# Attention and expert kernel on eight cores: the tables that order each engine's work, written anew

### Which function is being tuned?

```python
x = conv_attn(x)      # group norm; q, k, v = nin(h, w, b); softmax(q k / 8) v over 1024 tokens; nin(wo); x + h
t = to_tokens(x)      # 16 images x 1024 tokens x 64 channels
t = t + causal_attn(layernorm(t), Wq, Wk, Wv)
t = t + experts(layernorm(t), gate_w, gate_b, weight1, weight2)

# experts: softmax over the tokens, the 8 best tokens of each of 32 experts
logits = einsum('bsd,ed->bse', x, gate_w) + gate_b
probs = softmax(logits, axis=1)
vals, idx = top_k(probs.transpose(0, 2, 1), 8)
pooled = einsum('bked,bke->bed', gathered, topv)
h = gelu(pooled @ weight1);  out = h @ weight2
outputs = zeros.at[idx].add(out * topv)
```

### What was edited?

Only tables change. Most values items are issued some slots later (`VALUE_SLOTS`); the four items of the first causal phase all come after that phase's last scores. Pieces of the maxima, additions of row sums (and which engine does them), bias, output copies and sides get other slots. Norm tiles are dealt out otherwise between VectorE, ScalarE (`ACT_NORMS`) and GpSimd (`POOL_NORMS`). Of the dummy matmuls, `FILL` falls from 14 at slot 53 and 16 at slot 1012 to 5 at slot 44, and `WARM` has 8 more ahead of the last gate logits, 4 more at the turn and 4 fewer ahead of the last sums. Everything that computes is the same.

```diff
 SIDES = {
-    ("p1.low0", 1): 0, ("p1.low1", 1): 0, ("p1.proj2", 1): 49, ("w", 1): 50, ("w", 0): 54, ("p1.proj3", 1): 54,
-    ("m1b", 0): 56, ("r1b", 0): 57, ("m1a", 1): 208, ("r1a", 1): 244, ("m1b", 1): 250, ("r1b", 1): 250,
-    ("f1.rs", 0): 274, ("f1.out", 0): 274, ("l1.stat", 0): 340, ("l1.norm", 0): 369, ("p2.tr", 0): 417,
-    ("p2.qa", 0): 449, ("p2.qb", 0): 450, ("m2a", 0): 500, ("r2a", 0): 500, ("f1.rs", 1): 508, ("f1.out", 1): 508,
-    ("l1.stat", 1): 564, ("m2b", 0): 608, ("r2b", 0): 610, ("l1.norm", 1): 610, ("p2.tr", 1): 641,
-    ("p2.qa", 1): 673, ("p2.qb", 1): 674, ("f2.rs0", 0): 710, ("m2a", 1): 740, ("r2a", 1): 740, ("f2.out0", 0): 740,
-    ("f2.rs1", 0): 785, ("l2.stat0", 0): 794, ("m2b", 1): 833, ("l2.norm0", 0): 833, ("r2b", 1): 834,
-    ("f2.out1", 0): 834, ("l2.stat1", 0): 882, ("moe.tr0", 0): 882, ("moe.lg0", 0): 898, ("l2.norm1", 0): 898,
-    ("f2.rs0", 1): 913, ("moe.tr1", 0): 929, ("f2.out0", 1): 929, ("l2.stat0", 1): 975, ("moe.lg1", 0): 977,
-    ("f2.rs1", 1): 983, ("l2.norm0", 1): 983, ("f2.out1", 1): 986, ("l2.stat1", 1): 1000, ("moe.tr0", 1): 1000,
-    ("moe.lg0", 1): 1000, ("l2.norm1", 1): 1015, ("moe.tr1", 1): 1015, ("moe.lg1", 1): 1015,
+    ("p1.low0", 1): 13, ("p1.low1", 1): 28, ("w", 1): 28, ("p1.proj2", 1): 48, ("w", 0): 50, ("m1b", 0): 54,
+    ("p1.proj3", 1): 55, ("r1b", 0): 60, ("m1a", 1): 174, ("r1a", 1): 244, ("m1b", 1): 257, ("r1b", 1): 257, ("f1.rs",
+    0): 272, ("f1.out", 0): 273, ("l1.stat", 0): 326, ("l1.norm", 0): 369, ("p2.tr", 0): 417, ("p2.qa", 0): 445,
+    ("p2.qb", 0): 449, ("m2a", 0): 499, ("r2a", 0): 502, ("f1.rs", 1): 506, ("f1.out", 1): 506, ("l1.stat", 1): 518,
+    ("m2b", 0): 607, ("l1.norm", 1): 618, ("r2b", 0): 623, ("p2.tr", 1): 640, ("p2.qa", 1): 673, ("p2.qb", 1): 678,
+    ("f2.rs0", 0): 708, ("m2a", 1): 719, ("r2a", 1): 743, ("f2.out0", 0): 743, ("l2.stat0", 0): 760, ("f2.rs1",
+    0): 785, ("l2.norm0", 0): 812, ("m2b", 1): 829, ("r2b", 1): 831, ("f2.out1", 0): 831, ("l2.stat1", 0): 878,
+    ("moe.tr0", 0): 881, ("l2.norm1", 0): 891, ("moe.lg0", 0): 919, ("f2.rs0", 1): 920, ("moe.tr1", 0): 920,
+    ("f2.out0", 1): 920, ("l2.stat0", 1): 944, ("moe.lg1", 0): 978, ("f2.rs1", 1): 983, ("l2.norm0", 1): 984,
+    ("f2.out1", 1): 990, ("moe.tr0", 1): 990, ("moe.lg0", 1): 990, ("moe.tr1", 1): 990, ("moe.lg1", 1): 1007,
+    ("l2.stat1", 1): 1007, ("l2.norm1", 1): 1015,
 }
 
-
 LATER = {
-    "pe": {("p1.proj2", 1): 1, ("w", 1): 2, ("w", 0): 1, ("p1.proj3", 1): 2, ("r1b", 0): 3, ("r1b", 1): -3,
-            ("f1.out", 0): -1, ("p2.qb", 0): 2, ("r2a", 0): 3, ("f1.out", 1): -2, ("p2.qa", 1): 16,
-            ("p2.qb", 1): 31, ("r2a", 1): 4, ("f2.out0", 0): -28, ("f2.out1", 0): -1, ("moe.tr0", 0): -1,
-            ("moe.tr1", 0): 1, ("f2.out0", 1): -32, ("moe.tr0", 1): -11, ("moe.lg0", 1): -8, ("moe.tr1", 1): -20,
-            ("moe.lg1", 1): -17},
-    "act": {("p1.proj3", 1): -4, ("r2a", 0): -2, ("r2a", 1): -2, ("l2.norm0", 0): -16, ("moe.tr0", 0): -1,
-            ("l2.norm1", 0): -1, ("l2.norm0", 1): -3, ("moe.tr0", 1): -17, ("moe.lg0", 1): -14,
-            ("moe.tr1", 1): -26, ("moe.lg1", 1): -23},
-    "dve": {("p1.proj2", 1): 2, ("p1.proj3", 1): 103, ("r1a", 1): 3, ("r1b", 1): 9, ("f1.rs", 0): 17,
-            ("f1.out", 0): 38, ("l1.norm", 0): 22, ("p2.tr", 0): 27, ("p2.qa", 0): 1, ("p2.qb", 0): 30,
-            ("f1.out", 1): 4, ("r2b", 0): 5, ("l1.norm", 1): 21, ("p2.tr", 1): 33, ("p2.qa", 1): 32,
-            ("p2.qb", 1): 32, ("f2.out0", 0): 7, ("f2.rs1", 0): 27, ("l2.norm0", 0): 2, ("r2b", 1): 14,
-            ("f2.out1", 0): 26, ("l2.norm1", 0): 13, ("f2.rs0", 1): 14, ("f2.out0", 1): 27, ("f2.rs1", 1): 6,
-            ("l2.norm0", 1): 9, ("f2.out1", 1): 8, ("moe.lg0", 1): 20, ("l2.norm1", 1): 1, ("moe.lg1", 1): 26},
-    "pool": {("l1.stat", 0): 25, ("l1.norm", 0): 17, ("l1.stat", 1): 46, ("l1.norm", 1): 19, ("l2.stat0", 0): 21,
-            ("l2.norm0", 0): 1, ("l2.stat1", 0): 18, ("l2.stat0", 1): 9, ("l2.norm0", 1): 7, ("l2.stat1", 1): 9},
+    "pe": {
+        ("p1.proj2", 1): 2, ("w", 1): 6, ("r1b", 0): 3, ("r1b", 1): -9, ("f1.rs", 0): 6, ("r2a", 0): 2, ("f1.rs", 1):
+        1, ("f1.out", 1): -1, ("p2.qa", 1): 20, ("p2.qb", 1): 27, ("f2.rs0", 0): 2, ("r2a", 1): 5, ("f2.out0", 0):
+        -28, ("f2.rs1", 0): 4, ("f2.out1", 0): -16, ("moe.tr0", 0): 1, ("moe.tr1", 0): 25, ("f2.out0", 1): -22,
+        ("moe.tr0", 1): 1, ("moe.lg0", 1): 2, ("moe.tr1", 1): 2,
+    },
+    "act": {
+        ("p1.proj3", 1): 2, ("r1b", 1): -2, ("l1.norm", 0): 32, ("p2.tr", 0): 7, ("p2.qa", 0): 5, ("p2.qb", 0): 25,
+        ("p2.tr", 1): 1, ("r2b", 1): 3, ("moe.tr1", 0): -3, ("moe.tr0", 1): -6, ("moe.lg0", 1): -4, ("moe.tr1", 1):
+        -3,
+    },
+    "dve": {
+        ("p1.proj2", 1): 3, ("p1.proj3", 1): 112, ("r1a", 1): 8, ("f1.out", 0): 28, ("l1.stat", 0): 15, ("l1.norm",
+        0): 42, ("p2.tr", 0): 21, ("p2.qb", 0): 38, ("f1.out", 1): 2, ("r2b", 0): 24, ("l1.norm", 1): 57, ("p2.tr",
+        1): 48, ("p2.qa", 1): 32, ("p2.qb", 1): 29, ("f2.out0", 0): 4, ("l2.norm0", 0): 24, ("f2.out1", 0): 18,
+        ("l2.stat1", 0): 11, ("l2.norm1", 0): 20, ("f2.rs0", 1): 22, ("f2.out0", 1): 34, ("l2.stat0", 1): 30,
+        ("f2.rs1", 1): 10, ("l2.norm0", 1): 16, ("f2.out1", 1): 13, ("l2.stat1", 1): 8, ("moe.lg0", 1): 26,
+        ("moe.lg1", 1): 30,
+    },
+    "pool": {
+        ("l1.stat", 1): 82, ("l2.stat0", 0): 16, ("l2.norm1", 0): 7, ("l2.norm0", 1): 6,
+    },
 }
 
 BEFORE = -1
 PIECE_SLOTS = {
-    (1, 0): [BEFORE] * 8 + [0, 1, 17, 33, 49, 51, 53, 54],
-    (1, 1): [57, 58, 59, 61, 81, 97, 114, 129, 145, 161, 177, 179, 193, 209, 225, 242],
-    (2, 0): [451, 453, 465, 481, 483, 497, 498, 499, 501, 502, 504, 505, 507, 509, 513],
-    (2, 1): [707, 708, 709, 711, 713, 721, 737, 739, 741, 742, 743, 745, 746, 747, 748],
+    (1, 0): [
+        BEFORE, BEFORE, BEFORE, BEFORE, BEFORE, BEFORE, BEFORE, BEFORE, 0, 0, 0, 0, 25, 30, 46, 54],
+    (1, 1): [
+        56, 63, 67, 76, 76, 84, 102, 115, 137, 139, 144, 156, 159, 202, 221, 226],
+    (2, 0): [
+        455, 478, 479, 481, 486, 497, 498, 505, 505, 506, 516, 518, 539, 557, 557],
+    (2, 1): [
+        702, 702, 708, 710, 710, 713, 717, 718, 719, 721, 737, 741, 751, 761, 780],
 }
 
-
 VALUE_SLOTS = [
-    [113, 146, 178, 210, 241, 243, 245, 246],
-    [337, 353, 369, 385, 418, 450, 482, 500],
-    [545, 577, 609, 611],
-    [657, 706, 738, 740],
-    [801, 817, 849, 850],
-    [929, 945, 961, 980],
+    [113, 182, 184, 184, 186, 243, 246, 246],
+    [356, 375, 375, 388, 422, 450, 482, 500],
+    [611, 615, 615, 616],
+    [686, 695, 739, 739],
+    [837, 837, 854, 854],
+    [949, 951, 979, 979],
 ]
+
 ADD_SLOTS = [
-    [0, 96, 125, 160, 185, 209, 241, 249],
-    [0, 362, 378, 417, 428, 453, 484, 498],
-    [0, 609, 0, 0],
-    [0, 715, 737, 743],
-    [0, 820, 850, 870],
-    [0, 932, 962, 983],
+    [0, 84, 106, 190, 193, 202, 206, 233],
+    [0, 363, 386, 431, 439, 473, 480, 504],
+    [0, 618, 0, 0],
+    [0, 699, 729, 763],
+    [0, 823, 837, 844],
+    [0, 904, 948, 959],
 ]
-VECTOR_ADDS = [[1, 3, 5], [1, 2, 3], [1], [], [1], [1, 3]]
-
+
+VECTOR_ADDS = [[4, 5, 6], [1, 2, 3], [1], [2], [3], []]
 TENSOR_ADDS = [0, 0, 2, 0, 0, 0]
-COPY_SLOTS = [241, 497, 609, 737, 849, 977]
-
-BIAS_SLOTS = [56, 52]
-
-HIDDEN_SLOT = 1015
+COPY_SLOTS = [252, 502, 638, 763, 881, 981]
+BIAS_SLOTS = [71, 153]
+HIDDEN_SLOT = 1001
 
 WARM = {
-    "start": 36, "project": 23, ("f2.rs1", 1): 0, ("f2.out1", 1): 0, ("moe.tr1", 1): 20, ("moe.lg1", 1): 0,
-    "turn": 35, "hidden": 0, "sums": 13,
+    "start": 36, "project": 23, ("f2.rs1", 1): 0, ("f2.out1", 1): 0, ("moe.tr1", 1): 20, ("moe.lg1", 1): 8, "turn": 39, "hidden": 0, "sums": 9,
 }
 
-FILL = {53: 14, 1012: 16}
-
-ROWS_BY_VECTOR = [("r1b", 0), ("r2b", 0), ("r2b", 1), ("r1a", 1), ("r1b", 1)]
+ROWS_BY_VECTOR = [
+    ("r1b", 0), ("r2a", 1), ("r2b", 0), ("r1a", 1),
+]
 
 ACT_NORMS = {
-    ("l1.norm", 0): 1, ("l1.norm", 1): 3, ("l2.norm0", 0): 2, ("l2.norm1", 0): 1, ("l2.norm0", 1): 2,
-    ("l2.norm1", 1): 0,
+    ("l1.norm", 0): 1, ("l1.norm", 1): 2, ("l2.norm0", 0): 2, ("l2.norm1", 0): 1, ("l2.norm0", 1): 1, ("l2.norm1", 1):
+    0,
 }
+
 POOL_NORMS = {
-    ("l1.norm", 0): 1, ("l1.norm", 1): 1, ("l2.norm0", 0): 1, ("l2.norm1", 0): 0, ("l2.norm0", 1): 1,
-    ("l2.norm1", 1): 1,
+    ("l1.norm", 0): 3, ("l1.norm", 1): 0, ("l2.norm0", 0): 0, ("l2.norm1", 0): 2, ("l2.norm0", 1): 1, ("l2.norm1", 1):
+    0,
 }
+
+
+FILL = {44: 5}
 
 
 STEPS = {

```

### What did one profiled run look like?

The page is one execution under the profiler, slowest core; times in us unless marked ns, Lnnn a source line. Parts: engine busy times, 40 slices in busy tenths (PEclk is TensorE's granted clock), DMA queues, the critical chain, the costliest instruction groups (busy, mean ns, idle before and its releaser), DMA issues.

```text
span 157.3 us, 2778 instructions; the slowest of 8 cores (153.1 to 157.3 us)
## 1 busy us (share of the span) xinstructions
PE 138.9 (88%) x995; PEld 83.8 (53%) x995; DVE 99.8 (63%) x286; ACT 68.1 (43%) x134; POOL 52.7 (33%) x54
## 2 busy tenths in 40 slices
PE   7579969789999999999998879999999778889891
PEld 7557537445453362344373436744664354488691
DVE  0666696999997449845689835789537563086011
ACT  2736226544444154496335593354464223244200
POOL 6052910051664702566920500823522318000000
PEclk9965556999999999999999999999999955799999
DMA  4899981000000000000000000000000000000004
GB/s 89 218 286 292 317 271 48 0 0 0 0 0 4 0 2 0 0 0 4 0 0 0 2 0 4 2 0 4 0 0 0 4 0 2 0 0 0 4 6 133
DMA packets 3344, 6.66 MB, mean 42 GB/s; under 512 B 762, under 2 KB 2554, under 8 KB 3074
## 3 DMA queue, kind: packets, MB, share of 16 engines
q1 hardware_dynamic: 2178, 5.77, 11.8%
q10 hardware_dynamic: 1152, 0.71, 2.0%
HBM read 5.95 MB, written 0.52 MB: 41 GB/s over the span
## 4 chain that ended last, share of the span: by engine, by line
PE 66%; DVE 15%; ACT 10%; issue 3%; DMA 3%; POOL 1%; ACTq 0%; DVEq 0%; POOLq 0%
PE values_out L849 15%; PE scores L828 8%; PE maxima_in L802 7%; DVE maxima L1406 6%; PE scores L830 6%; ACT probs L1088 4%; PE proj_ps L758 4%; PE maxima_in L774 3%; DMA xt<-in_x_t 3%; PE fin_ps L736 3%; PE values_out L856 2%; PE fin_ps L766 2%; PE fin_ps L781 2%; PE proj_ps L977 1%; PE scores L960 1%
## 5 line engine op out<-in xcount | busy, mean ns | idle before, releaser
L1088 ACT ACTIVATE probs<-scores 128x512 f32<-128x512 f32 (+3 forms) x62 | 31.1, 517 | 31.9 <-PE scores L830 29.1
L1406 DVE TENSOR_REDUCE maxima<-maxima_in 128x1 f32<-128x512 f32 (+3 forms) x62 | 34.2, 580 | 9.4 <-PE maxima_in L802 8.8
L565 POOL TENSOR_TENSOR prob_sum<-prob_sum,probs 128x1024 f32<-128x1024 f32 (+2 forms) x11 | 22.3, 2024 | 19.0 <-ACT probs L1088 9.8
L828 PE MATMUL scores<-queries_lo,keys_hi 72*128 72x512 f32 (+3 forms) x62 | 26.1, 421 | 1.9 <-ACT probs L1088 1.3
L802 PE MATMUL maxima_in<-keys,queries 128*128 128x512 f32 (+3 forms) x62 | 24.5, 437 | 1.6 <-DVE maxima L1406 1.5
L830 PE MATMUL scores<-queries,keys 128*128 128x512 f32 (+3 forms) x62 | 22.5, 364 | 0.0
L828 PEld LDWEIGHTS scores<-queries_lo,keys_hi 72*128 72x128 f32 x62 | 12.0, 193 | 14.0 <-ACT probs L1088 10.1
L849 PE MATMUL values_out<-probs,x_sb 128*64 128x512 f32 x64 | 17.0, 616 | 0.5 <-ACT probs L1088 0.3
L802 PEld LDWEIGHTS maxima_in<-keys,queries 128*128 128x128 f32 x62 | 12.4, 212 | 8.7 <-issue 6.7
L1167 POOL TENSOR_TENSOR ln_rstd<-ln_var,minus_half 128x4 f32<-128x4 f32 (+1 forms) x6 | 8.6, 1430 | 25.0 <-DVE ln_var L1361 17.9
L849 PE MATMUL values_out<-probs,normed 128*64 128x512 f32 (+3 forms) x60 | 12.0, 453 | 0.5 <-ACT probs L1088 0.3
(11 more groups left out here) (202 smaller groups left out, 214.2 us busy)
## 6 DMA issues: line engine op xcount, KB each, us to landing
w_sb<-in_w SPq DMA_DIRECT2D x2, 2048.0 KB, 16.4
xt<-in_x_t SPq DMA_DIRECT2D x2, 256.0 KB, 4.8
x_sb<-in_x SPq DMA_DIRECT2D x2, 256.0 KB, 7.0
out<-t_all SPq DMA_DIRECT2D x5, 64.0 KB, 1.7
out<-t_all ACTq DMA_DIRECT2D x3, 64.0 KB, 1.8
channel_consts<-in_by_channel ACTq DMA_DIRECT2D x1, 176.5 KB, 6.9
masks_f<-in_shape_masks ACTq DMA_DIRECT2D x2, 64.0 KB, 6.5
masks_f<-in_shape_masks ACTq DMA_DIRECT2D x1, 128.0 KB, 7.9
```

Of the source, the lines that this page charges most:

```text
L565: ins = ops.tensor_tensor(view(total[:, :]), view(base[:, :]), view(new), ALU.add)
L828: pe.matmul(bank, keys_hi[s][n][:, key_cols(t)], queries_lo[s][n][:, columns], start=not masked, stop=False, skip_group_check=masked)
L1088: nc.scalar.activation(probs[:, i % NP, lo:hi], scores[:, (PHASE_START[d] // GRAIN + u) % NST, 0:hi - lo], ACT.Exp, scale=SCALE).then_inc( ...
L1406: V.reduce_max(maxima[s][:, c, h:h + 1], maxima_in[:, p % NM, 0:w * P], AX.X).then_inc(maxima_taken, 1)
```

### What were the times without the change?

| | us |
|---|---|
| median of 3 runs (lowest, highest) | 158.51 (158.25, 159.03) |
| the profiled execution: its own time | 159.12 |
| its span, slowest core (all cores) | 157.3 (153.1 to 157.3) |
| PE busy | 138.9 (88%) |
| DVE busy | 99.8 (63%) |
| ACT busy | 68.1 (43%) |
| POOL busy | 52.7 (33%) |

### What was predicted before the run?

TensorE was taken to bound the middle of the kernel, leaving only its idle time to win. The terms -1.0 - 0.8 + 0.8 gave -1.0 us: 157.5 us predicted, range 155.3 to 160.0.

### Faster or slower?

| | before | after |
|---|---|---|
| median of 4 runs, us | 158.74 | 167.45 |
| lowest and highest, us | 158.25, 159.03 | 166.02, 175.97 |
| span of the profiled execution, slowest core | 157.3 | 164.2 (159.6 to 164.2) |
| PE busy | 138.9 (88%) | 139.1 (85%) |

A forecast was written before the change was run, and what follows sets the result against it.

The forecast's parts named there:

- the price of the dummies: Whole kernel: 17 fewer dummies, priced at 0.11 us each, but most stand where TensorE waits anyway.
- where TensorE is always busy, order can give nothing: Between 40 and 48 us TensorE is busy for all 8.00 us, so another order of the same instructions gains nothing.
- late values as a reserve of work: First causal phase: values held back leave TensorE about four items while the norm takes ScalarE (88 to 96 us); 1.0 us back.
- The other two terms: Between 24 and 137 us: 0.8 us back from TensorE's waits; about 0.8 us lost because late values hold four buffers longer.
- the ceiling: 24 to 137 us: waits for maxima 1.5, exponentials 1.3, second output 1.0; 3.8 us is the most reordering can recover directly.
- The way it might have been slower: Bursts of values and paired maxima make TensorE wait twice per phase, 0.5 us in each of six: 160.5 us; slower 0.28.
- The dip near the end: Tail, 128 to 136 us: granted clock 0.54 with 6.16 us busy; sides nearly keep their order, so it stays.

### Why was the prediction wrong?

Forecast was a small gain, from 158.5 to 157.5 us; measured was a loss of 5.1%, 8 us.

**The main cause.** The largest single part is the cut of dummy matmuls from 14 to 5 early in the first phase. With them alone put back into the changed kernel the time fell from 1.051 to 1.031 of the kernel before, 3.2 us. Without them TensorE had 1.0 us idle between 28 and 32 us and 1.5 between 32 and 36 on the slowest core, in waits of at most 1.15 us for VectorE, and the granted clock fell from 2.4 to 1.2 GHz for 6.8 us, from 34.8 to 41.7 us there and on the other cores from between 31.0 and 35.1 us on, in a stretch where TensorE is busy for 10.5 of 12 us. With 14 dummies, which fill most of the longest wait (0.39 us left; idle 0.6 and 1.4 us in the two windows on core 1), it stayed at 2.4 GHz on all eight. That run put back number and place of the dummies together; with 5 dummies at the old place in the order of before, three of eight cores lost the clock. The Trainium skill, page "TensorE: Matmul & The Clock Gate", section "A second HAM failure mode: psum-queue depth-cycling", tells of a kernel in which short idle times between groups of matmuls bring the clock down again and again; this trace agrees that short ones can be enough, its longest wait ahead of the fall being 1.15 us, but shows one fall in this stretch and no repeated ones.

The other 5 us lie mostly in the order, and in part perhaps in the dummies of the tail. Put back to the tables of before from slot 700 on, these dummies included, with the pieces of the second attention and the 14 dummies, the kernel took 56.0 us from the third row sums to the end of ScalarE's last issue of output transfers, where it had taken 58.9 (before: 56.4), and 18.0 between the second and third row sums instead of 19.5 (before: 17.1). In that run 1.4 us of the loss up to the second row sums stayed, and 0.9 between the second and third; the last stage was 0.4 us shorter than before. Between the third and the sixth row sums, ahead of the tail's dummies, 1.4 us came back, and those are order. Behind the sixth, order and dummies are not told apart. Three of that run's four executions still took 163.2 to 163.4 us, only 0.9 us under the 164.1 with the 14 dummies alone: in the profiled one, two cores kept half clock for 17 us in the tail. Which single entries hold the loss is open.

**The step that failed: the price of the dummies.** The forecast priced 17 fewer dummies by their own duration, 0.11 us each, and put them at nothing because they stand where TensorE waits. Just there they earn their keep: what the change to 5 at an earlier slot cost was the clock of the next 7 us, 2.3 us of the first phase.

**The second step: "where TensorE is always busy, order can give nothing".** No run here speaks against it for a gain, but it says nothing of a loss. The window of 40 to 48 us was full before and almost full after (7.87 of 8 us), but partly at half clock. Busy time has to be read beside the clock.

**The third step: late values as a reserve of work.** The gain of 1.0 us expected around the second image's norm, between 88 and 96 us, didn't come: from the second to the third row sums TensorE was idle for 3.8 us (median of the cores) where it had been for 2.1, and the stage grew by 2.4 us. One norm tile did leave ScalarE's chain. But VectorE's pieces came between the output and the statistics of the second image; with the pieces back at their slots of before the stage was 1.0 us shorter. And the second half of the query projection was issued 2.1 us after the first instead of 0.8, behind a values item and two pieces, so that TensorE stood for 1.07 us ahead of the row sums (0.17 before); with that item and the two pieces put back the kernel took 165.87 us, not to be told from the changed one. The changed values slots alone, in the kernel before, came to 0.998 (0.993 to 1.003) of it: 0.8 us won in the first phase, 1.6 lost from the second to the third row sums.

**The other two terms.** 0.8 us were expected back from the waits for maxima, exponentials and the second output, 3.8 us together and called the ceiling, and 0.8 lost by buffers held longer. These three waits fell by 0.4 us in all (maxima 0.7 less, exponentials 0.3 more). They were no ceiling: TensorE was idle for 8.8 of the 113 us between 24 and 137 us, with 1.5 us of waits for ScalarE's copies ahead of the gate logits that the list left out. In the changed kernel it was idle for 14.7 of them. Two of the larger waits had no term at all, 2.6 us for the rows of the maxima (before 0.6) and 1.1 for a projection that the 14 dummies had stood ahead of; 2.3 us went to the row sums, not for a held buffer but for GpSimd's additions.

**The way it might have been slower** was named as bursts of values and bunched maxima, 0.5 us in each of six phases. The direction was right. The values slots alone weren't it, as that run shows; putting the pieces of the second attention's first image back gave about half a us net.

**The row sums on GpSimd** weren't in the forecast at all. The last phase's additions went from VectorE to GpSimd, and TensorE waits 2.3 us for them, the largest wait of the new profile. From the last output copy to these row sums it is 2.25 us (before 0.64), about the size of the 1.4 us lost between the third and sixth row sums; with the tables of before from slot 700 on it is 0.64 again. But given back to VectorE at their slots of before, within the new order, in a run that put back several other parts too, they delayed the reciprocal by 1.6 us and nothing was gained.

**The tail.** The dip near the end was expected to stay as it was. It grew: half clock for 13.7 us on four cores and 6.8 to 10.2 on the others, before 10.2 on three and 3.4 to 6.8 on five. On the slowest core it begins within the wait of 2.3 us for the row sums. The stage from the last row sums to the end of ScalarE's last issue is 1.1 us longer (30.3 us, before 29.2).

### What carries over to other kernels?

Dummy matmuls in a wait can be worth the clock that they hold in the busy stretch behind it, far more than their own time: before taking any out, look at how idle TensorE is around them and whether TensorE bounds what comes next. A table of orders is not a sum of entries: a part put back alone moved the wait to another place twice here, so compare kernels by marks that every core passes and that keep their place in both orders, and put back whole stages first. An engine at 100% in a window leaves little to win there and much to lose.

### What did the hardware show that was not expected?

- The second stretch at half clock, early in the first phase between 31 and 42 us, comes core by core: with 5 dummies in the order of before three of eight cores had it, for 6.8 us, and took 31.9 to 32.0 us for the stage, the others 29.4 to 29.5. A price read from one core can be wrong by 2.4 us. With one values item and two pieces put back in the changed kernel, one core had it for 3.4 us only and took 31.3.
- The metric takes the slowest core. In that run's profiled execution the three cores with the dip were ahead and the slowest core had none, and the kernel took 0.7% more; in the changed kernel all eight had it, and 2.0% came back with the 14 dummies.
- With the 14 dummies and everything from slot 700 on put back, two cores kept half clock from about 127 to 144 us and had spans of 160.4 and 161.4 us, while a core without a dip in the tail had 153.8: from the last row sums to the end of ScalarE's last issue the core at 161.4 took 32.5 us and the other 26.5.
